# The transposed mask of a cross-attention layer added by four 64x64 tile products

**Profile.** The page is one execution under the profiler, slowest core; times in us unless marked ns, Lnnn a source line. Parts: engine busy times, 40 slices in busy tenths (PEclk is TensorE's granted clock), DMA queues, the critical chain, the costliest instruction groups (busy, mean ns, idle before and its releaser), DMA issues. The chain is left out here.

```text
span 1863.1 us, 37506 instructions
## 1 busy us (share of the span) xinstructions
PE 1587.9 (85%) x13687; PEld 1331.0 (71%) x13712; DVE 1244.7 (67%) x3308; ACT 935.3 (50%) x2255; POOL 608.3 (33%) x812
## 2 busy tenths in 40 slices
PE   4999758998759999937999999967888659999996
PEld 3777545664359999936777788755665449999996
DVE  3888646776479899845555555444766478888885
ACT  1222124555347777724555555542655326666663
POOL 1233222221113232215556666531221112434342
PEclk9988768999879999969999999985999769999998
DMA  4000046551356877840000000006552235756664
GB/s 140 1 1 0 1 93 136 120 119 36 118 173 200 240 203 214 246 113 1 1 1 2 1 2 1 1 19 149 138 129 66 74 130 182 211 177 210 197 191 104
DMA packets 123578, 193.07 MB, mean 104 GB/s; under 512 B 14616, under 2 KB 97240, under 8 KB 120280
## 3 DMA queue, kind: packets, MB, share of 16 engines
q1 hardware_dynamic: 108816, 170.89, 31.1%
q0 software_dynamic: 14592, 19.93, 6.0%
HBM read 154.94 MB, written 37.75 MB: 103 GB/s over the span
## 5 line engine op out<-in xcount | busy, mean ns | idle before, releaser
L970 PE MATMUL e_U<-e_XT_lo,e_WU_hi 128*128 128x256 f32 (+1 forms) x1032 | 298.0, 289 | 2.9 <-DVE e_XT_lo L1199 2.9
L971 PE MATMUL e_U<-e_XT_hi,e_WU_hi 128*128 128x256 f32 (+1 forms) x1032 | 291.8, 283 | 0.0
L972 PE MATMUL e_U<-e_XT_hi,e_WU_lo 128*128 128x256 f32 (+1 forms) x1032 | 291.7, 283 | 0.0
L857 POOL DMA_INDIRECT e_y<-e_YS,e_to_u x76 | 121.4, 1597 | 377.5 <-DVE e_YS L1209 185.3
L970 PEld LDWEIGHTS e_U<-e_XT_lo,e_WU_hi 128*128 128x128 f32 (+1 forms) x1032 | 192.2, 186 | 6.7 <-DVE e_XT_lo L1199 3.7
L971 PEld LDWEIGHTS e_U<-e_XT_hi,e_WU_hi 128*128 128x128 f32 (+1 forms) x1032 | 192.1, 186 | 0.0
L972 PEld LDWEIGHTS e_U<-e_XT_hi,e_WU_lo 128*128 128x128 f32 (+1 forms) x1032 | 192.0, 186 | 0.0
L1191 DVE TENSOR_TENSOR e_WU_lo<-e_WU,e_WU_hi 128x512 fp32r<-128x512 f32 (+1 forms) x258 | 172.3, 668 | 14.2
L2248 ACT ACTIVATE a_PR<-a_S,a_negmax 128x128 f32<-128x128 f32 (+1 forms) x256 | 105.9, 425 | 138.4 <-DVE a_negmax L2180 134.0
L1682 ACT ACTIVATE x_PT<-x_T 128x1024 f32<-128x1024 f32 x128 | 130.8, 1022 | 76.6 <-PE x_T L1811 49.1
L1023 ACT ACTIVATE e_WU_hi<-e_WU 128x512 fp32r<-128x512 f32 (+1 forms) x258 | 155.5, 603 | 0.0
(11 more groups left out here) (373 smaller groups left out, 4493.6 us busy)
## 6 DMA issues: line engine op xcount, KB each, us to landing
e_WU<-in_L_ffn_w SPq DMA_DIRECT2D x30, 1024.0 KB, 7.9
e_WU<-in_L_ffn_up_proj SPq DMA_DIRECT2D x23, 704.0 KB, 4.3
e_WU<-in_L_ffn_gate_proj SPq DMA_DIRECT2D x23, 704.0 KB, 5.8
e_WD<-in_L_ffn_w SPq DMA_DIRECT2D x15, 1024.0 KB, 13.0
e_WD<-in_L_ffn_down_proj SPq DMA_DIRECT2D x23, 640.0 KB, 7.6
x_k_rows<-x_K SPq DMA_DIRECT2D x16, 512.0 KB, 2.9
x_Ks<-x_k_rows SPq DMA_DIRECT2D x32, 256.0 KB, 4.3
x_q_rows<-x_Q SPq DMA_DIRECT2D x16, 512.0 KB, 3.1
```

Of the source, the lines that this page charges most:

```text
L857: pool.indirect_dma_start(out=y_rows, out_offset=where, in_=YS[n][:, t, :], in_offset=None, compute_op=ALU.add).then_inc(s_ys[n], 16)
L970: pe.matmul(o, hi, XT_lo[n][:, kk, :], start=(kk == 0), stop=False)
L971: pe.matmul(o, hi, XT_hi[n][:, kk, :], start=False, stop=False)
L972: last = pe.matmul(o, lo, XT_hi[n][:, kk, :], start=False, stop=(kk == DT - 1))
```

**Starting point.**

- time, median of 3 runs: 1859.56 us (1859.48 to 1863.23)
- time of the profiled execution: 1864.88 us
- span of the profiled execution: 1863.1 us
- TensorE matmul (PE) busy: 1587.9 us, 85%
- TensorE weight load (PEld) busy: 1331.0 us, 71%
- VectorE (DVE) busy: 1244.7 us, 67%
- ScalarE (ACT) busy: 935.3 us, 50%
- GpSimd (POOL) busy: 608.3 us, 33%

**Task.**

```python
def _L0_xattn_ref(query, key, value, attn_mask, Wq, bq, Wk, bk, Wv, bv, Wo, bo):
    q = proj(query, Wq, bq)
    k = proj(key, Wk, bk)
    v = proj(value, Wv, bv)
    scores = jnp.einsum('bhqd,bhkd->bhqk', q, k) / np.sqrt(DK).astype(jnp.float32)
    scores = jnp.where(attn_mask[None, None, :, :], jnp.float32(-1000000000.0), scores)
    attn = jax.nn.softmax(scores, axis=-1)
    ctx = jnp.einsum('bhqk,bhkd->bhqd', attn, v)
    ...

# mask: (256, 256), the same for all sequences and heads
x = x + _L0_xattn_ref(_layernorm(x, axis=-1), ctx_1024, ctx_1024, mask_SxS2_bk1, ...)
```

**Change tried.** The two mask products of a pair become four, each of a 64x64 block of the identity with 64 partitions of the mask and 512 columns. For the first head the blocks lie on the diagonal of the array (partitions 0 to 63 to outputs 0 to 63, 64 to 127 to 64 to 127). For the second head the mask is read from a copy whose halves are swapped, so that its blocks lie off the diagonal. The sync engine makes the copy once, by two transfers.

```diff
             masknegT = sb("masknegT", [P, TT, SEQ], BF16)
+            masknegT_swapped = sb("masknegT_swapped", [P, TT, SEQ], BF16)
+            s_swapped = sem("mask_T_swapped")
...
             for s in range(-3, BATCH):
+                if s == -1 and masked:
+                    sp.wait_ge(s_maskn, 2)
+                    for h in range(2):
+                        sp.dma_start(masknegT_swapped[64 * (1 - h):64 * (2 - h), :, :], masknegT[64 * h:64 * (h + 1), :, :])\
+                          .then_inc(s_swapped, 16)
                 if real(s + 2):
                     k_load(s + 2)
...
                 if masked:
-                    for kk in range(2):
-                        last = pe.matmul(T2[:, kk * BANK:(kk + 1) * BANK], ident_bf[:, :], flat(masknegT[:, :, :]),
-                                         start=False, stop=True, skip_group_check=True)
+                    if n == 0:
+                        pe.wait_ge(s_swapped, 32)
+                    for kk, turned in enumerate((masknegT, masknegT_swapped)):
+                        for h in range(2):
+                            r = 64 * (h if kk == 0 else 1 - h)
+                            last = pe.matmul(T2[64 * h:64 * (h + 1), kk * BANK:(kk + 1) * BANK], ident_bf[r:r + 64, r:r + 64],
+                                             flat(turned[r:r + 64, :, :]), start=False, stop=True, skip_group_check=True)
                 last.then_inc(s_T, 1)
```

**Predicted.** TensorE was taken to set the loop's pace (busy 38.64 of 40 us). 53 pairs at 0.18 us give 9.5 us, less one for other waits: 1859.6 - 8.5, about 1851 us, range 1844 to 1860.

**Effect.** New time over old: 0.9961, so close to no change.

| | before | after |
|---|---|---|
| time, median of 7 runs | 1859.48 us (1856.02 to 1863.85) | 1851.58 us (1845.83 to 1853.81) |
| profiled execution, its own time | 1864.88 us | 1848.23 us |
| span of the profiled execution | 1863.1 us | 1846.4 us |
| TensorE matmul (PE) busy | 1587.9 us | 1573.8 us |

The medians lie 7.9 us apart; the ratio of the times on record is 0.9961, with a 95% interval of 0.9943 to 0.9979, which is 3.9 to 10.6 us. The two profiled executions differ by 16.7 us, twice as much as the medians: that of before lies above all seven runs of its kernel, that of after in the lower half of its own.

What follows compares the result with a forecast made beforehand.

Steps and rivals of the forecast that it cites:

- the time hidden behind the row maximum: First cross layer's loop: scores wait for the row maximum 11 times, 4.7 us, hiding the gain there and leaving 53 pairs.
- All four overlap: Mask stage of each of 64 head pairs: four quarter products overlap, losing about one of two 512-column streams, 0.18 us.
- waits for the exponent don't hide it: Mask stage on TensorE's order and the chain to the exponent, for which ScalarE waits 45.0 us: gain not hidden there.
- waits that come nearer: Loop of the first cross layer: other waits, such as for the row maximum, take one microsecond off the 9.5 us.
- The copy costs nothing: Swapped mask copy: two small transfers, made before the loop needs them; no time was charged.
- The way to the other side: Mask stage: tiles over the same 64 outputs don't overlap; 0.05 us a pair, 3 us more, 1863 us; slower 0.09.

**Why the prediction was right.**

The kernel became about 8 us faster (1859.48 to 1851.58 us, ratio 0.9961, 95% interval 0.9943 to 0.9979), and the forecast was 1851 us. The main cause is the one it named: the four 64x64 products of a pair run at the same time, so that the mask stage streams 512 columns once instead of twice. From the first mask product to the scores behind it, it shrank from 0.54 to 0.34 us (the medians over the pairs that have such scores), on an engine that sets the pace of the loop. With both heads' products on the same two diagonal blocks, all else unchanged, the stage took 0.55 us again and the kernel 1858.63 us, a ratio of 1.0 to the kernel before; in the same set of runs the kernel before took 1856.95 us and the changed one 1850.97 us. The mechanism held. One term of the sum, the time hidden behind the row maximum, was misread, and that the total came out so near is luck.

- *All four overlap, worth 0.18 us a pair.* Right: 0.20 us. The profile before had shown sharing by row groups and by column groups apart; that both work at once was an inference. It held, with all four starts within 0.01 us.
- *The stage lies on TensorE's order and on the way to the exponent, so waits for the exponent don't hide it.* Right for most pairs. Exponents follow each other sooner by 0.17 to 0.20 us wherever TensorE alone sets the pace: in the last pairs of the loop, where no further sequence is being prepared, on most pairs. It is not so for the first of each full step of 8 pairs in which a further sequence is prepared: its exponent stands in ScalarE's program behind the conversion of the next queries (x_Q), which waits for VectorE, and starts 388.92 - 387.67 = 1.25 us after its first mask product, where the pair ahead of it takes 384.98 - 384.52 = 0.46 us. ScalarE's wait for the mask products, which fell from 45.0 to 39.7 us, is no measure of the gain: with two other pieces of work moved earlier the loop is shorter still and that wait is 45.9 us.
- *It is hidden in 11 pairs, where the scores wait for the row maximum, and about one more microsecond is lost to waits that come nearer.* The first half was misread. The row of 11 times and 4.7 us is idle time of the weight load, about 0.42 us each. The same 0.42 us stand there in pairs where nothing is named, and the scores start 0.53 or 0.54 us after the first mask product in both cases, so before the change the maximum hid nothing. In the timelines of TensorE and of its weight load, kernel before:

```profile
376.09 0.60 PE L1811 MATMUL x_T<-x_masknegT,ident_bf 128*128 128x512 bf16 x2
376.63 0.50 PE L1827 MATMUL x_S<-x_Ks,x_Qs 48*128 48x256 f32 x4
...
378.34 0.60 PE L1811 MATMUL x_T<-x_masknegT,ident_bf 128*128 128x512 bf16 x2
378.87 0.50 PE L1827 MATMUL x_S<-x_Ks,x_Qs 48*128 48x256 f32 x4
```

```profile
376.62 0.30 PEld L1827 LDWEIGHTS x_S<-x_Ks,x_Qs 48*128 48x128 f32 x4 [0.42 <-issue]
...
378.87 0.30 PEld L1827 LDWEIGHTS x_S<-x_Ks,x_Qs 48*128 48x128 f32 x4 [0.42 <-DVE x_NM L1571]
```

The second half was too small: what takes part of the gain are waits that appear once the stage is shorter. Of 54 intervals between exponents at full clock, 54 * 0.20 = 10.8 us were to be had and 7.7 us arrived. The forecast had taken off 11 * 0.18 and 1 us, together 3.0 us, and 3.1 us were lost: that these agree is luck. In each of the four full steps of 8 pairs 0.6 of 1.6 us were lost. The largest part, 0.33 us, is the fifth pair's: its scores wait 0.26 us for the maximum, which VectorE takes late because the statistics of a layer norm precede it. This is the wait that the forecast had named as one that comes nearer. With these statistics moved earlier on VectorE, and the turn of the normed rows moved earlier on TensorE, the interval between exponents there fell on the mean from 3.29 to 2.96 us. About 0.2 us are the first pair's, whose exponent waits behind x_Q as said; that is read from the trace, and no run tests it. Before the change the query projection already waited at this point (1.4 us in five times); its wait of 0.30 us for the low part of the turned rows, which the forecast did not name, as it did not name x_Q, mattered little: without it the two intervals around it fell by 0.04 and 0.05 us. In all the full step fell by another 0.4 us with the two moves; the same moves in the kernel before gave 0.04 us.
- *The copy costs nothing, being made before it is needed.* Right in the trace: the sync engine issues it from 263.5 to 264.0 us, it lands 6.7 us after its issue, and the first mask product comes at 292.4 us. No run leaves the copy out alone; the kernel that keeps it and loses the overlap took as long as the kernel before, within 0.15%.
- *The way to the other side: two blocks over the same 64 outputs don't overlap, and four issues cost 3 us more.* It didn't happen. The kernel with the overlap undone shows what it would have cost: 158.06 us instead of 157.40 from the 9th to the 63rd exponent, 0.7 us for 54 pairs, where the forecast had put 3 us for 64, so the extra issues alone were overpriced by a factor of about four.

**What to carry to other kernels.**

Two full-array products of which half the array multiplies zeros can become four quarter products that run together, if each quarter of the array gets one of them; that may need a copy of an operand on other partitions, and with two of the quarters used twice over nothing was gained here. Price such a change by the interval from its first product to the next one behind it, then look at which work of other engines lies between the same two points: that work keeps its length, and what it outlasts is lost. A row of waits that names another engine is not yet hidden time: look whether the same wait stands where that engine is not named, and whether the instruction starts any later for it. Where run times scatter by 8 us, compare starts of the same instruction over a stretch at full clock: two traces of the same code agreed there to 0.01 us in 150 us.

**What the runs showed of the hardware.**

Row blocks and column blocks work together. The two blocks of the first head stand on different partitions of the operands and write different partitions of one bank of T2; the blocks over the same output partitions write different banks. No product was held up: 0.40 us for each product and for each pair of records, starts within 0.01 us. With the same four products on two of the blocks they took 0.62 us. The Trainium skill, page "TensorE: Matmul & The Clock Gate", section "Part 3: Packing small matmuls — row/col tiling", gives the span of a pack, which it measured with blocks of 32 rows and 32 columns, as that of one product and about 4 ns more for each further one; the trace agrees for these blocks of 64, with 0.40 us for two and the other two 0.01 us behind. The Trainium skill, page "TensorEngine Tiling (Array Packing)", section "Gotcha 1: PSUM Pressure", says that different row tiles cannot access the same bank at the same time; the first head's two blocks do so here with no delay, so the measurement decides for this arrangement, where they write different partitions of it.

The granted clock at the start of the loop changes from trace to trace. Windows from 290 to 305 us, first of the changed kernel, then of the one with both heads on the diagonal, then of the kernel before with the two moves (width, busy us and count of PE, PEld, DVE, ACT and POOL, granted clock, DMA share, GB/s):

```profile
290.00:305.00 15.00, 14.07 (x97) 9.17 (x97) 7.96 (x41) 6.24 (x9) 4.06 (x6) 0.66 0.59 141
```

```profile
290.00:305.00 15.00, 13.85 (x117) 7.99 (x116) 9.26 (x48) 7.12 (x9) 4.78 (x6) 0.89 0.60 144
```

```profile
290.00:305.00 15.00, 14.23 (x81) 8.52 (x80) 7.66 (x38) 6.21 (x8) 4.82 (x6) 0.65 0.62 141
```

The first eight steps from exponent to exponent took 22.3 us in the trace of before and 23.7 and 25.5 us in the two traces of the changed kernel, in spite of shorter stages; the kernel before with the moves took 25.0 us. So the low clock came with either form of the mask, and set in before the first mask product. In these traces it outweighs the shorter stages of the first eight pairs by 1.4 to 3.2 us. With one or two traces of each kernel it stays open whether the change makes it more frequent, and what sets it.
